# Seven state sums by transfers that add on arrival, two mixes in other steps, and other orders in fill and drain

**Profiler page.** One profiled execution on the slowest core, in us unless ns is written; L12 is line 12 of the kernel. 1 busy time (PEld: TensorE's weight loads), 2 busy tenths in 40 slices (PEclk: granted clock), 3 DMA queues, 4 the chain that ended last, 5 costly groups with the idle time before them and its releaser, 6 DMA issues.

```text
span 1449.4 us, 29493 instructions
## 1 busy us (share of the span) xinstructions
PE 1263.6 (87%) x10743; PEld 1095.4 (76%) x10743; DVE 1280.8 (88%) x2808; ACT 892.0 (62%) x1902; POOL 1290.4 (89%) x621
## 2 busy tenths in 40 slices
PE   2554969899998989999898989989899999989998
PEld 1434857888787877878787887878788787868896
DVE  6967999999999999999999999999999999899641
ACT  3756658575766758475775758576675847565211
POOL 3999979999999999999999999999999999998122
PEclk8555989999999999999999999999999999999999
DMA  6040303214060413306050321406041330502033
GB/s 234 8 160 1 134 1 118 75 60 147 16 192 14 147 47 118 89 17 190 16 183 9 134 73 62 145 17 192 15 148 45 119 89 17 176 16 61 16 60 87
DMA packets 63619, 124.91 MB, mean 86 GB/s; under 512 B 4146, under 2 KB 54515, under 8 KB 55027
## 3 DMA queue, kind: packets, MB, share of 16 engines
q1 hardware_dynamic: 63474, 123.03, 27.3%
HBM read 113.58 MB, written 9.44 MB: 85 GB/s over the span
## 4 chain that ended last, share of the span: by engine, by line
POOL 43%; issue 26%; DVE 14%; PE 13%; ACT 3%; DMA 2%; POOLq 0%; SPq 0%; DVEq 0%; ACTq 0%
POOL yside L461 21%; POOL v L450 16%; DVE h L838 6%; PE mb L1092 6%; POOL mixT L473 5%; PE mb L1111 3%; PE hT L1079 2%; ACT ytmp L552 2%; DVE qkv L890 1%; DMA late<-rw_rows 1%; DVE acc L890 1%; PE mb L1120 1%; PE mb L1101 1%; DVE y L857 1%; DVE mb L906 1%
## 5 line engine op out<-in xcount | busy, mean ns | idle before, releaser
L838 DVE TENSOR_TENSOR_SCAN h<-abar,v 128x512 f32<-128x512 f32 x512 | 619.8, 1212 | 3.7 <-POOL v L450 2.5
L450 POOL TENSOR_TENSOR v<-u,bb 128x1024 f32<-128x1024 f32 x256 | 604.2, 2364 | 0.1
L540 ACT ACTIVATE abar<-dt,negA 128x512 f32<-128x512 f32 x512 | 355.3, 694 | 332.2 <-DVE h L838 327.8
L1092 PE MATMUL mb<-whi,xhi 128*128 128x192 f16 x2048 | 506.3, 247 | 1.1 <-DVE acc L890 0.8
L1092 PE MATMUL mb<-wlo,xhi 128*128 128x192 f16 x2048 | 506.0, 247 | 0.0
L1092 PE MATMUL mb<-whi,xlo 128*128 128x192 f16 x2048 | 505.9, 247 | 0.0
L461 POOL TENSOR_TENSOR yside<-yside,ytmp 128x768 f32<-128x768 f32 x224 | 413.6, 1847 | 43.3 <-ACT ytmp L552 42.6
L1079 PE MATMUL hT<-ident,h 128*128 128x128 f32 x2048 | 288.4, 287 | 127.1 <-ACT ytmp L552 71.6
L1079 PEld LDWEIGHTS hT<-ident,h 128*128 128x128 f32 x2048 | 241.6, 148 | 162.6 <-DVE h L838 128.5
L890 DVE SCALAR_TENSOR_TENSOR acc<-mb,rws,acc 128x192 f32<-128x192 f32 x896 | 312.8, 407 | 39.8 <-PE mb L1092 37.9
L552 ACT ACTIVATE ytmp<-hT,cs 128x256 f32<-128x256 f32 x720 | 286.7, 465 | 50.3 <-DVE y L857 24.5
(11 more groups left out here) (132 smaller groups left out, 1152.5 us busy)
## 6 DMA issues: line engine op xcount, KB each, us to landing
bb<-b_rows SPq DMA_DIRECT2D x64, 1024.0 KB, 9.2
late<-rw_rows SPq DMA_DIRECT2D x64, 512.0 KB, 7.5
xt<-x_dram SPq DMA_DIRECT2D x16, 512.0 KB, 5.9
out_dram<-outt SPq DMA_DIRECT2D x15, 512.0 KB, 2.9
late<-Wqkv_dram SPq DMA_DIRECT2D x1, 3072.0 KB, 11.7
wo<-Wo_dram SPq DMA_DIRECT2D x1, 1024.0 KB, 7.5
b_rows<-dtl SPq DMA_DIRECT2D x16, 32.0 KB, 1.6
rw_rows<-rwT SPq DMA_DIRECT2D x16, 32.0 KB, 4.5
```

Source lines behind the costliest of these rows:

```text
L450: g.tensor_tensor(v[:, n % 4], u[:, i % 2], bb[:, n, :].unsqueeze(1).broadcast_to([P, CH, L]), ALU.mult).then_inc(v_done, 1)
L540: a.activation(abar[half][:], dt[:, i % 2, half, :], ACT.Exp, scale=negA[:, half, n:n + 1]).then_inc(abar_done, 1)
L838: w.tensor_tensor_scan(h[:, n % 2, half, :], abar[half][:], v[:, n % 4, half, :], 0.0, ALU.mult, ALU.add).then_inc(scan_done, 1)
L1092: ins = m.matmul(dst, s[:, xs, c, t * P:(t + 1) * P], wt[:, c, e * QKV:(e + 1) * QKV], start=j == 0, stop=j == len(parts) - 1)
```

**Timings so far.**

- time, median of 3 runs: 1453.54 us (1453.47 to 1454.12)
- profiled execution: 1451.63 us, span 1449.4 us, mean granted TensorE clock 0.952
- busy: TensorE, VectorE, ScalarE, GpSimd: 1263.6, 1280.8, 892.0, 1290.4 us
- chain that ended last, by engine: GpSimd 43%, issue 26%, VectorE 14%, TensorE 13%, ScalarE 3%, transfers 2%
- idle of GpSimd ahead of its adds into `yside`: 43.3 us, mostly for ScalarE's scaling
- idle of GpSimd ahead of its mixes: 80.4 us, 66.9 of it for the spread weights' loads, in fill and drain above all
- transfers: 124.91 MB, 27.7% of the 16 engines' time

**Reference program.**

```python
# x: (16, 512, 256); state space layer, then mixture-gated attention, each with a residual
def step(h, inp):                      # 16 states n per channel
    x_t, dt_t, B_t, C_t = inp
    A_bar = jnp.exp(dt_t[:, :, None] * A)
    h = A_bar * h + dt_t[:, :, None] * B_t[:, None, :] * x_t[:, :, None]
    y_t = jnp.einsum('bdn,bn->bd', h, C_t)      # the sum over the states
    return (h, y_t)
...
return y + x * D_param                          # the skip term
...
q = jnp.einsum('bte,bted->btd', rw, jnp.einsum('btc,ecd->bted', hidden_states, q_proj))
...
mixed = attn[:, :, None, :] * rw[..., None]     # the mix
return jnp.einsum('bted,edc->btc', mixed, o_proj)
...
x = x + _L0_attn_ref(_layernorm(x, axis=-1), ...)
x = x + _L0_ffn_ref(_layernorm(x, axis=-1), ...)
```

**Modification.** For states 1 to 7 GpSimd no longer adds: it issues a transfer that adds `ytmp` into `yside` in SBUF as it arrives (`accum_op`), each after the one before has landed. In these states tile 0 goes the same way (ScalarE scales it, `yside` and `ytmp` have a fourth tile), so VectorE leaves out seven readouts and adds tile 0's partial sum once, at step 13 (`fold`). For state 1 tile 0 is written by ScalarE into `yside` directly. The addition of x to the skip term is a transfer too. The mixes of tiles 2 and 3 move from steps 1 and 2 to 3 and 4, that of tile 1 from step 15 to step 0 of the next iteration. In the drain the last batch's spread weights go to the buffer of v, which is free by then, and the split of the similarity matrix moves behind other setup work.

```diff
-MIX_AT = {1: 2, 2: 3}
+MIX_AT = {3: 2, 4: 3}
...
-READ_ORDER = [(n, k) for n in range(NS) for k in range(2) if k == 0 or n not in OFF]
+BY_DMA = list(range(1, 8))
+BY_POOL = [n for n in OFF if n not in BY_DMA]
+FOLD_AT = 13
+READ_ORDER = [(n, 0) for n in BY_POOL] + [(NS - 1, k) for k in range(2)]
...
+def added(b, n):
+
+    if n % NS in BY_DMA:
+        return 16 * (b * len(BY_DMA) + BY_DMA.index(n) + 1)
+    return b * len(BY_POOL) - (len(BY_POOL) if n < 0 else 0) + BY_POOL.index(n % NS) + 1
...
-        ytmp = sb("ytmp", [P, 2, T - 1, D])
-        yside = sb("yside", [P, T - 1, D])
+        ytmp = sb("ytmp", [P, 2, T, D])
+        yside = sb("yside", [P, T, D])
...
-                        wait_filled(e, i, "pv" if k else "pt23")
+                        if i == LAST - 1:
+                            wait(e, scan_done, NB * 2 * NS)
+                            wait(e, mixed, (i - 2) * T)
+                        else:
+                            wait_filled(e, i, "pv" if k else "pt23")
...
             def add_c(i, n):
 
-                wait(pool, scaled_c, scaled(i, n))
+                pool.wait_ge(scaled_c, scaled(i, n))
                 if n == 0:
 
+                    pool.wait_ge(y_begun, (i + 1) * 16)
                     wait(pool, read_out, i * READS)
+                elif n - 1 in BY_DMA:
+                    pool.wait_ge(landed_c, added(i, n - 1))
                 else:
-                    wait(pool, added_c, scaled(i, n) - 1)
-                g.tensor_tensor(yside[:], y_next[:, 1:4, :] if n == 0 else yside[:], ytmp[:, n % 2],
-                                ALU.add).then_inc(added_c, 1)
+                    pool.wait_ge(added_c, added(i, n - 1))
+                if n in BY_DMA:
+                    first = 1 if n == BY_DMA[0] else 0
+                    g.dma_start(yside[:, first:T, :], ytmp[:, n % 2, first:T, :], accum_op=ALU.add).then_inc(landed_c, 16)
+                else:
+                    g.tensor_tensor(yside[:, 1:T, :], (y_next if n == 0 else yside)[:, 1:T, :], ytmp[:, n % 2, 1:T, :],
+                                    ALU.add).then_inc(added_c, 1)
...
                 for n in range(NS):
                     if "scan" in before and n == 0:
                         add_c(i - 1, NS - 2)
+                    if "output" in on and n == 0:
+                        mix_heads(i - 1, i - 3, 1)
                     if "scan" in on:
+                        if n - 2 in BY_DMA:
+                            add_c(i, n - 2)
                         if n + 2 < NS:
                             b_times_u(i, n + 2)
-                        if n - 2 in OFF:
+                        if n - 2 in BY_POOL:
                             add_c(i, n - 2)
...
-                            g.tensor_tensor(y_next[:], y_next[:], xt[:], ALU.add).then_inc(pool_prep, 1)
+                            g.dma_start(y_next[:], xt[:], accum_op=ALU.add).then_inc(y_begun, 16)
...
-                wait(act, added_c, i * SCALES + max(n - 1, 0))
-                for t in (2, 3, 1):
-                    if t == 1:
+                if n - 2 in BY_DMA:
+                    act.wait_ge(landed_c, added(i, n - 2))
+                elif i > 0 or n > 1:
+                    act.wait_ge(added_c, added(i, n - 2 if n > 1 else (-2, -3)[n]))
+                if n == BY_DMA[0]:
+                    wait(act, y_folded, i)
+                for t in (2, 3, 0, 1) if n in BY_DMA else (2, 3, 1):
+                    if t == 1 and n not in BY_DMA:
 
                         act.wait_ge(read_out, read_by_vector(i, n, 0))
-                    ins = a.activation(ytmp[:, n % 2, t - 1, :], hT[t // 2][:, t % 2 * D:(t % 2 + 1) * D], ACT.Copy,
+                    dst = yside[:, 0, :] if t == 0 and n == BY_DMA[0] else ytmp[:, n % 2, t, :]
+                    ins = a.activation(dst, hT[t // 2][:, t % 2 * D:(t % 2 + 1) * D], ACT.Copy,
                                        scale=cs[:, i % 2, t, n:n + 1])
...
+            def fold(i):
+
+                dve.wait_ge(landed_c, added(i, BY_DMA[-1]))
+                dve.wait_ge(read_out, read_by_vector(i, FOLD_AT - 1, 0))
+                w.tensor_tensor(y[:], y[:], yside[:, 0, :], ALU.add).then_inc(y_folded, 1)
...
-                    if reads:
+                    if reads and m not in BY_DMA:
                         readout(j, m, 0)
```

More of the change, by code:

```diff
@@ L123 @@
 ACT_PREP = ["xn", "abs", "exp", "softplus"]
-POOL_PREP = ["skip", "yinit", "u"]
+POOL_PREP = ["skip", "u"]
 ACT_PROJ = ["xh", "hi0", "hi1"]
@@ L169, in scan_attention_kernel @@
         causal = sb("causal", [P, P], BF16)
-        ones = sb("ones", [P, P])
         restart = sb("restart", [P, T, NE])
@@ L226, in scan_attention_kernel @@
         x2 = late[:, 2 * T * L:].rearrange("p (b t c) -> p b t c", b=3, t=T)
+        last_rw = v[:].rearrange("p n h l -> p (n h l)").rearrange("p (k j c) -> p k j c", k=2, j=KO)
         spread_rw = late[:, 0:2 * T * L].rearrange("p (k j c) -> p k j c", k=2, j=KO)
@@ L241, in scan_attention_kernel @@
         outt = sb("outt", [P, T, D])
+        ones = outt[:, 0, 0:P]
         abar = [bank(f"abar{half}") for half in range(CH)]
@@ L266, in scan_attention_kernel @@
         read_out = sem("read_out")
-        scaled_c, added_c = sem("scaled_c"), sem("added_c")
+        scaled_c, added_c, landed_c = sem("scaled_c"), sem("added_c"), sem("landed_c")
+        y_folded = sem("y_folded")
         act_proj = sem("act_proj")
@@ L271, in scan_attention_kernel @@
         rw_stored, rw_spread = sem("rw_stored"), [sem(f"rw_spread{k}") for k in range(2)]
-        v_twice = sem("v_twice")
+        v_twice, y_begun = sem("v_twice"), sem("y_begun")
         mixed = sem("mixed")
@@ L392, in one @@
                     if i + 2 < NB:
-                        e.wait_ge(pool_prep, step(POOL_PREP, "yinit", i + 1))
+                        e.wait_ge(y_begun, (i + 2) * 16)
                         load_x(i + 2)
@@ L406, in one @@
                     for k in range(2):
-                        wait_filled(e, i, "pv" if k else "pt23")
+                        if i == LAST - 1:
[3 more added lines that the diff above has]
+                            wait_filled(e, i, "pv" if k else "pt23")
                         for odd in range(2):
                             rows = rw_rows[(i - 2) % 2].rearrange("(j h) t -> h j t", h=2)[odd][:, k * 2 * P:(k + 1) * 2 * P]
-                            e.dma_start(spread_rw[odd * HD:(odd + 1) * HD, k],
+                            e.dma_start((last_rw if i == LAST - 1 else spread_rw)[odd * HD:(odd + 1) * HD, k],
                                         rows.partition_broadcast(HD)).then_inc(rw_spread[k], 16)
@@ L429, in _ @@
             g.memset(causal[:], 0.0).then_inc(pool_const, 1)
-            g.memset(ones[:], 1.0).then_inc(pool_const, 1)
+            g.memset(ones, 1.0).then_inc(pool_const, 1)
             g.memset(dtl[:], 1.0).then_inc(pool_const, 1)
@@ L473, in mix_heads @@
                 g.tensor_tensor(mixT[:, t % 2], atT[:, t * P:(t + 1) * P].unsqueeze(1).broadcast_to([P, KO, P]),
-                                spread_rw[:, t // 2, :, t % 2 * P:(t % 2 + 1) * P], ALU.mult).then_inc(mixed, 1)
+                                (last_rw if b == NB - 1 else spread_rw)[:, t // 2, :, t % 2 * P:(t % 2 + 1) * P], ALU.mult).then_inc(mixed, 1)
             def one(i):
@@ L488, in one @@
                     if "prepare" in on:
-                        if n == 7:
+                        if n == 6:
                             wait(pool, act_prep, step(ACT_PREP, "xn", i + 1))
@@ L494, in one @@
                             g.tensor_tensor(y_next[:], xn[:], over_tiles(dskip[:]), ALU.mult).then_inc(pool_prep, 1)
-                        if n == 8:
+                        if n == 7:
                             wait(pool, pool_prep, step(POOL_PREP, "skip", i + 1))
-                            g.tensor_tensor(y_next[:], y_next[:], xt[:], ALU.add).then_inc(pool_prep, 1)
+                            g.dma_start(y_next[:], xt[:], accum_op=ALU.add).then_inc(y_begun, 16)
                         if n == 12:
@@ L507, in one @@
                             b_times_u(i + 1, n - 14)
[L508 to L511, removed]
+                    if "attend" in on and n == 14:
+                        wait_read(pool, i, "pv")
+                        mix_heads(i, i - 2, 0)
             iterations(pool, one)
@@ L531, in set_up_constants, with split_similarity @@
                 a.activation(sgate[:], sgate[:], ACT.Exp, scale=-1.0).then_inc(act_setup, 1)
+            def split_similarity():
                 act.wait_ge(vec_setup, step(VEC_SETUP, "sim", 0))
@@ L575, in one @@
                         set_up_constants()
+                    if i == -1 and n == 12:
+                        split_similarity()
                     if "scan" in on:
@@ L734, in set_up_constants, with split_similarity @@
                 w.reciprocal(sgate[:], sgate[:]).then_inc(vec_setup, 1)
+                dve.wait_ge(pool_const, 9)
```

(20 more changed lines are left out.)

**After the run.** The edit cost 3.4% of the run time.

The changed kernel took 1504.34 us (median of 4 runs, 1499.85 to 1506.93) against 1453.83 us for the kernel before (median of 4 runs): 1.0344 times as long, 95% interval 1.0319 to 1.0368. The profiled execution's span went from 1449.4 to 1498.1 us.

The account below looks back on a forecast made before the run. GpSimd was taken to bound the kernel. A batch of 79.5 us, 3.7 less, over about 15 steady batches gave 55 us, with 2 to 4 us from drain and setup possibly offset by moved mixes: 1398 us, range 1368 to 1448.

Parts of the forecast that it names:

- GpSimd sets the pace: In the steady batches GpSimd, busy 78.3 us of 80, was held to set the pace of an 83.2 us batch.
- The distance to the next engines is the gain: Per steady batch, not GpSimd's 14.7 us but the distance to VectorE and TensorE near 76: 79.5 us, 3.7 less.
- VectorE's relief: Per batch VectorE loses seven readouts (3.2 us) and gains a fold of about 0.4, going from 78.4 to 75.6 us.
- ScalarE's scaling of tile 0: Per batch ScalarE scales seven more tiles, 3 us if each takes a readout's time, on an engine busy 53 of 80.
- It still fits: In steps 3 to 9, each adding transfer may take 4 to 5 us, which fits a step of about 5.2 us.
- The way to a slower kernel that the prediction named: Seven chained transfers of 6 us or more with issue lengthen steps: batch about 86.5 us, kernel 1505; slower given 0.18.
- Fill, drain and mixes: Two drain mixes and moved setup may give 2 to 4 us; mixes moved to steps 0, 3, 4 may cost as much.

**Why the prediction was wrong.**

The prediction was 1398 us (range 1368 to 1448) and faster; the kernel took 1504.34 us and was slower. A batch, in 16 steps of one state each, was to fall by 3.7 us and grew by 4.4.

**The main cause.** A batch grew from 82.78 to 87.16 us. The part that made it so is the chain of seven adding transfers, each waiting for the landing of the one before: with the same issues and waits but 128 KB per transfer (tile 1 only, the rest left out of the sum) the kernel took 1458.6 us, and with 384 KB, VectorE reading tile 0 itself and without the fold (VectorE's one addition of tile 0's partial sum), 1450.6 us. And nothing stood against the loss, because the relief of GpSimd was worth nothing between fill and drain: with these adds cut to an eighth of their columns in the kernel before, and no transfers, a batch took 82.78 us, the same.

**"GpSimd sets the pace" was the step that failed.** It was read from 78.3 us busy of 80. That share was real and said only that GpSimd had little slack. What VectorE waited for in two batches of the kernel before (857 to 1022 us), in us in total, times, longest:

```profile
DVE acc L890 <- PE mb L1092: 3.6, 10, 0.6
DVE xlo L1009 <- ACT xhi L585: 1.7, 2, 0.9
DVE nb L1031 <- PE mb L1102: 1.5, 2, 0.8
DVE dt L1023 <- ACT norm L692: 0.8, 2, 0.4
DVE y L857 <- PE hT L1079: 0.3, 2, 0.2
```

GpSimd stands in no line, nor in the same lists of TensorE and ScalarE, while GpSimd itself waited 4.9 us for ScalarE's scaling: the trace of before held this answer. TensorE, ScalarE and VectorE hand each other scans, turned states and expert results, and a batch takes 82.78 us with GpSimd 65 or 78 us busy of 80. The chain of the profile before gave GpSimd 43%, which fits two paths that end nearly together, of which a chain follows one; with GpSimd relieved the same work's chain shows TensorE 47%, VectorE 34%, GpSimd 2%. The Trainium skill, "Perfetto Trace Analysis", section "Identifying the Most-Contended Engine", calls occupancy a fair measure for GpSimd and says to optimize the engine with the highest first. By that rule GpSimd, at 89% of the span, was the engine to relieve; here the measurement decides against it.

**"The distance to the next engines is the gain" was mis-sized.** It was worked out from busy times (VectorE 75.6 and GpSimd 76.5 us per batch after the change, so 79.5 with waits). The gaps of VectorE and TensorE before were not waits for GpSimd but for each other and for ScalarE, so they stay when GpSimd is relieved. With GpSimd's adds cut in the kernel before and VectorE's seven readouts left out too, both at no price, a batch took 81.2 us, 1.6 less than before and not 3.7. That run took 1419.2 us, some 12 us of its gain in the fill: even a free transfer would have fallen short of the forecast, though inside its range. VectorE's share counted, so TensorE alone does not set the pace; how the loop divides among the engines was not measured further.

**VectorE's relief was too large by the fold.** Seven readouts (3.2 us by their durations) less a fold of 0.4 was the sum. The fold took 1.2 to 1.8 us in the steady batches, and it stands in VectorE's own order in step 13: that step grew by 1.4 us, the relieved steps 2 to 7 shrank by 0.6 in sum. ScalarE's scaling of tile 0 was put at nothing, since ScalarE was busy 53 us of 80. Steps 2 to 7 took 28.8 us before, 27.2 with both reliefs free, and 28.2 with the 128 KB transfers, where ScalarE scales tile 0. TensorE waited for ScalarE's scaling 3.7, 7.0 and 11.9 us in the same 165 us of these three. So the scaling seems to take back part of the relief; no run isolates it.

**"It still fits" failed though the landing was sized right.** The prediction held that a landing of 4 to 5 us still fits a step of 5.2; 4.9 was measured. But from a landing to the next issue another half microsecond passes, and the transfer behind that of x took 6.6 us; the seven came 5.9 us apart in the batch read, 5.7 in the mean. They do not slow the steps in which they run, as two `ytmp` buffers take up the lag. It is paid behind them: ScalarE waits 2.6 and 2.1 us for the landings before it scales the next states, TensorE for ScalarE, VectorE for TensorE, and steps 8 and 10 to 12 grow by 3.6 us. Lag 3.6 and fold 1.4 less 0.6 of relief make the 4.4 us per batch. The way to a slower kernel that the prediction named (6 us with the issue, 86.5 us per batch, 1505 us) is close in its number, and right that the chain of transfers costs. But it had the steps of the transfers longer and GpSimd standing behind them, where the loss came in later steps through ScalarE's buffers, so that 1505 is so near 1504 is partly luck. It was given too small a chance, as the estimates of 4 to 5 us for the landing and 1 us for the issue already made up the step or more.

**Fill, drain and mixes.** A gain of 2 to 4 us less a like cost was forecast. All of the change without the state transfers took 1447.4 us, 0.33% less than before, at 82.70 us per batch, so the moved mixes cost nothing there. In the changed kernel the first add of state 0 came 4.9 us earlier and the time from the last one to the end was 1.9 us shorter. The 15 intervals between grew by 55.4 us; 55.4 - 4.9 - 1.9 is the 48.6 us by which the span grew (48.7 from the rounded spans).

**Not isolated:** how much of the 1.6 us per batch, which both reliefs win at no price, would be left with a fold in a step where it does not wait.

**What to carry to other kernels.**

An engine that is 98% busy need not set the pace: look first whether any other engine waits for it, then cut its work in a run that need not compute the full result, and take the gain from the length of the loop that is left, not from the next engine's busy time. In a chain of transfers that each wait for the last, a link costs the time from issue to landing and what passes until the next issue. Where that is longer than the step, double buffers take up a small excess (5.4 us in steps of 5.2 here) and move the bill of a larger one (5.7) to the steps behind. Put a transfer with a deadline where no large load runs.

**What the runs showed of the hardware that was not expected.**

- **Adding transfers.** In SBUF, issued by GpSimd: 3.0 us for 128 KB, 3.9 to 4.2 for 384, 4.9 for 512. From 3.0 and 4.9 an estimate is 2.4 us and 0.5 us per 100 KB. The Trainium skill, "DMA: Bandwidth & Descriptors", section "Anatomy of one DMA — SWDGE (gpsimd) path", gives 2.0 us and 436 KB per us for a transfer issued by GpSimd, by estimate 3.2 us for 512 KB: the fixed part is near, the bytes went at about half that rate here. The plain store of 512 KB, 2.9 us before, took 5.1 to 5.7 us in nine of the thirteen batches in which it ran beside them, and 2.9 to 3.0 in the other four.
- **The fold ends with GpSimd's instruction.** A VectorE addition of 128x256 with both inputs in SBUF took 1.2 to 1.8 us in the steady batches, where a readout of that size from PSUM takes 0.46. VectorE's fold and GpSimd's instructions around it, by the timelines of the changed kernel:

```profile
695.82 1.25 DVE L919 TENSOR_TENSOR y<-y,yside 128x256 f32<-128x256 f32 x1
```

```profile
694.43 2.36 POOL L467 TENSOR_TENSOR v<-u,bb 128x1024 f32<-128x1024 f32 x1
696.75 2.54 POOL L497 TENSOR_TENSOR mixT<-atT,late 128x1024 f32<-128x1024 f32 x1
...
706.17 2.35 POOL L497 TENSOR_TENSOR mixT<-atT,late 128x1024 f32<-128x1024 f32 x1
```

The fold ends at 697.07, 0.28 us after GpSimd's product (696.79), and the mix that starts meanwhile takes 2.54 us instead of 2.35. In all 11 steady batches the fold ended 0.27 or 0.28 us after a GpSimd instruction, whenever it had begun. In the drain of the run with 128 KB transfers one fold began just after an add of GpSimd had ended, with GpSimd's next instruction 2 us away, and took 0.41 us. The Trainium skill, "SBUF — State Buffer", section "🔬 SBUF: two separate sides", says that a VectorE operation with two SBUF inputs and a GpSimd operation that reads SBUF exclude each other on a shared pair of ports for a whole instruction. These rows agree; no run took GpSimd's instruction away in the steady batches.
